# Experts of a soft mixture: one matmul for gate and up, and the gated rows sent to the tokens before the down projection

### What does this kernel compute?

```python
x = _layernorm(x, norm_g, norm_b)
se = _layernorm(slot_embeds, slot_g, slot_b) * scale
logits = jnp.einsum('bnd,esd->bnes', x, se)
dispatch = jax.nn.softmax(logits, axis=1)
combine = jax.nn.softmax(logits.reshape(x.shape[0], x.shape[1], -1), axis=-1)
slots = jnp.einsum('bnd,bnes->besd', x, dispatch)
gate = jax.nn.gelu(jnp.einsum('besd,edf->besf', slots, Wg) + bg[None, :, None, :], approximate=False)
up = jnp.einsum('besd,edf->besf', slots, Wu) + bu[None, :, None, :]
eout = jnp.einsum('besf,efo->beso', gate * up, Wd) + bd[None, :, None, :]
eout = eout.reshape(eout.shape[0], -1, eout.shape[-1])
return jnp.einsum('bns,bso->bno', combine, eout)
```

### What was edited?

Gate and up of a pair come from one product of 512 columns into one bank; for that the two weight tensors lie in one tile. The gated rows are no longer transposed: they are the stationary operand of a product with the combine weights, which gives the hidden features of the tokens, [feature, token], for each of the pair's two experts and two feature halves. The down product then works on the tokens. For the first six pairs the down weights are stationary, 32 columns each, in four column groups of bank 1, summed in PSUM over the pairs on top of the down bias, which eight small products put there ahead of the loop. That sum is copied to SBUF, and one product with a selection matrix adds its four groups and turns it into bank 0. For the last two pairs the tokens' features are stationary and the result goes straight to bank 0.

```diff
-HIDDEN_BANKS = (1,) * (PAIRS - 1) + (4,)
-UP_BUFFERS, EO_BUFFERS = 3, 4
+TURNED = PAIRS - 2
+GU_BUFFERS = 3
+TOKEN_BANKS = ((2, 3), (6, 7))
...
+        wgu = loaded[:, :].rearrange("p (s e f) -> p e s f", s=2, e=E1)
...
+            def copy_tokens(p):
+
+                act.wait_ge(s["gt_psum"], p + 1)
                 if p >= 2:
-                    act.wait_ge(s["eo_psum"], p - 1)
-                act.activation(hmid_t[:, p % 2, :], ps[:, HIDDEN_BANKS[p], 0:F1], ACT.Copy).then_inc(s["hmt_ready"], 1)
+                    act.wait_ge(s["y_psum"], p - 1)
+                first = TOKEN_BANKS[p % 2][0]
+                act.activation(g_tok[:, p % 2, :, :].rearrange("p (j k) n -> p j (k n)", j=2),
+                               ps[:, first:first + 2, 0:F1], ACT.Copy).then_inc(s["gt_ready"], 1)
...
             for p in range(1, PAIRS):
-                if p < PAIRS - 1:
-                    gelu(p)
-                if p == PAIRS - 2:
-                    gelu(p + 1)
-                copy_hidden(p - 1)
-            copy_hidden(PAIRS - 1)
+                gelu(p)
+                copy_tokens(p - 1)
+            copy_tokens(PAIRS - 1)
...
+                dve.scalar_tensor_tensor(out=gu[:, p % GU_BUFFERS, :, :].rearrange("p g f -> p (g f)"),
+                                         in0=ps[:, 4 + p % 2, :], scalar=d_sum[:, p:p + 1],
+                                         in1=bias[:, p, :, :].rearrange("p g f -> p (g f)"), op0=ALU.mult, op1=ALU.add)\
+                   .then_inc(s["gu_ready"], 1)
...
-            def add_down_bias(p):
-                dve.wait_ge(s["eo_psum"], p + 1)
-                if p >= EO_BUFFERS:
-                    dve.wait_ge(s["y_psum"], p - EO_BUFFERS + 1)
-                dve.tensor_tensor(eo[:, p % EO_BUFFERS, :], ps[:, 2 + p % 2, 0:OWN], bd[:, p, :], ALU.add)\
-                   .then_inc(s["eo_ready"], 1)
...
+            dve.wait_ge(s["y_psum"], TURNED)
+            dve.tensor_copy(yt, ps[:, 1, 0:N]).then_inc(s["yt_ready"], 1)
...
-                for bank, weight, done in ((4, wg, "g_psum"), (6, wu, "u_psum")):
-                    for j in range(2):
-                        ins = mm(ps[64 * j:64 * j + 64, bank + p % 2, 0:F1], slots_t[:, 2 * p + j, :],
-                                 weight[:, 2 * p + j, :], start=True, stop=True)
-                    ins.then_inc(s[done], 1)
-
-            def transpose_hidden(p):
+                for j in range(2):
+                    ins = mm(ps[64 * j:64 * j + 64, 4 + p % 2, :].rearrange("p (g f) -> p g f", g=2), slots_t[:, 2 * p + j, :],
+                             wgu[:, 2 * p + j, :, :], start=True, stop=True)
+                ins.then_inc(s["gu_psum"], 1)
+
+            def down_bias(p):
+
+                c = p % 4
+                mm(ps[32 * c:32 * c + 32, 1, 0:N], bd[:, p, :], combine_t[:, p, :], start=(p < 4), stop=False)
+
+            def to_tokens(p):
+
                 pe.wait_ge(s["hmid_ready"], p + 1)
-                if p >= 1 and HIDDEN_BANKS[p] == 1:
-                    pe.wait_ge(s["hmt_ready"], p)
-                for k in range(2):
-                    ins = tp(ps[:, HIDDEN_BANKS[p], k * 128:(k + 1) * 128], up[:, p % UP_BUFFERS, k * 128:(k + 1) * 128], ident)
-                ins.then_inc(s["hmt_psum"], 1)
-
-            def down(p):
-
+                if p == 0:
+                    pe.wait_ge(s["slots_ready"], 2)
                 if p >= 2:
-                    pe.wait_ge(s["eo_ready"], p - 1)
-                pe.wait_ge(s["hmt_ready"], p + 1)
+                    pe.wait_ge(s["gt_ready"], p - 1)
                 for k in range(2):
                     for j in range(2):
...
-            def back(p):
-
-                pe.wait_ge(s["eo_ready"], p + 1)
-                ins = mm(ps[:, 0, 0:OWN], combine_t[:, p, :], eo[:, p % EO_BUFFERS, :], start=(p == 0), stop=(p == PAIRS - 1))
+                        rows = slice(SLOTS * j, SLOTS * j + SLOTS)
+                        ins = mm(ps[:, TOKEN_BANKS[p % 2][j], k * N:(k + 1) * N],
+                                 gu[rows, p % GU_BUFFERS, 1, k * 128:(k + 1) * 128], combine_t[rows, p, :], start=True, stop=True)
+                ins.then_inc(s["gt_psum"], 1)
+
+            def down(p):
+
+                pe.wait_ge(s["gt_ready"], p + 1)
+                for c in range(4):
+                    e, k = 2 * p + c // 2, c % 2
+                    if p < TURNED:
+                        ins = mm(ps[32 * c:32 * c + 32, 1, 0:N], wd[:, e, k, :], g_tok[:, p % 2, c, :],
+                                 start=False, stop=(p == TURNED - 1))
+                    else:
+                        ins = mm(ps[:, 0, 0:OWN], g_tok[:, p % 2, c, :], wd[:, e, k, :],
+                                 start=(p == TURNED and c == 0), stop=(p == PAIRS - 1 and c == 3))
                 ins.then_inc(s["y_psum"], 1)
+
+            def gather():
+
+                pe.wait_ge(s["yt_ready"], 1)
+                mm(ps[:, 0, 0:OWN], yt, w["select"], start=False, stop=False)
...
+            for p in range(PAIRS):
+                down_bias(p)
             for p in range(PAIRS):
                 if p + 2 < PAIRS:
                     first_layers(p + 2)
-                transpose_hidden(p)
+                to_tokens(p)
                 if p >= 1:
                     down(p - 1)
-                if p >= 3:
-                    back(p - 3)
-            back(PAIRS - 3)
+            gather()
             down(PAIRS - 1)
-            back(PAIRS - 2)
-            back(PAIRS - 1)
```

More of the change, by code:

```diff
@@ L95 @@
 ln_psum ln_max combine_exp ls_psum ls_max dispatch_exp dt_psum dt_act dt_dve ct_psum ct_dve ct_act bias_in
-sl_psum slots_ready g_psum u_psum gate_in gate_ready up_ready hmid_ready hmt_psum hmt_ready eo_psum eo_ready y_psum
+sl_psum slots_ready gu_psum gu_ready gate_ready hmid_ready gt_psum gt_ready y_psum yt_ready
 out_ready out_saved
@@ L135, in build @@
         minus_half = sb("minus_half", [128, 8])
-        context = sb("context", [128, 2 * T])
+        loaded = sb("loaded", [128, 4 * T])
+        context = loaded[:, 0:2 * T]
         ctx_t = context[:, 0:T]
@@ L139, in build @@
         g_t = sb("g_t", [128, C, N])
-        early = sb("early", [128, 2 * T])
+        early = loaded[:, 2 * T:4 * T]
         mask0 = early[:, 0:T]
@@ L226, in build @@
         slots_t = lg[:, 2, 0:NS].rearrange("p (e n) -> p e n", e=E1)
-        eo = lg[:, 2, NS:NS + EO_BUFFERS * OWN].rearrange("p (s n) -> p s n", s=EO_BUFFERS)
-        gate, hmid_t = (weighted[:, 0, i * 2 * F1:(i + 1) * 2 * F1].rearrange("p (s f) -> p s f", s=2) for i in range(2))
-        up = weighted[:, 1, 0:UP_BUFFERS * F1].rearrange("p (s f) -> p s f", s=UP_BUFFERS)
+        yt = lg[:, 2, NS:NS + N]
+        g_tok = weighted[:, 0, 0:2 * 4 * N].rearrange("p (s c n) -> p s c n", s=2, c=4)
+        gu = weighted[:, 1, 0:GU_BUFFERS * 2 * F1].rearrange("p (s g f) -> p s g f", s=GU_BUFFERS, g=2)
         hid = lg[:, 0, 0:512]
@@ L495, in gelu @@
             def gelu(p):
[L496 to L501, removed]
+                act.wait_ge(s["gu_ready"], p + 1)
+                act.activation(gu[:, p % GU_BUFFERS, 0, :], gu[:, p % GU_BUFFERS, 0, :], ACT.Gelu).then_inc(s["gate_ready"], 1)
+            def copy_tokens(p):
+                act.wait_ge(s["gt_psum"], p + 1)
                 if p >= 2:
-                    act.wait_ge(s["eo_psum"], p - 1)
-                act.activation(hmid_t[:, p % 2, :], ps[:, HIDDEN_BANKS[p], 0:F1], ACT.Copy).then_inc(s["hmt_ready"], 1)
+                    act.wait_ge(s["y_psum"], p - 1)
+                first = TOKEN_BANKS[p % 2][0]
+                act.activation(g_tok[:, p % 2, :, :].rearrange("p (j k) n -> p j (k n)", j=2),
+                               ps[:, first:first + 2, 0:F1], ACT.Copy).then_inc(s["gt_ready"], 1)
             gelu(0)
@@ L820, in _ @@
                     step(dve.reciprocal(d_sum[:, :], d_sum[:, :]))
-            dve.wait_ge(s["bd_in"], 16)
             dve.wait_ge(s["bias_in"], 32)
@@ L825, in gate_and_up @@
             def gate_and_up(p):
[L827 to L838, removed]
+                dve.wait_ge(s["gu_psum"], p + 1)
+                if p >= GU_BUFFERS:
+                    dve.wait_ge(s["gt_psum"], p - GU_BUFFERS + 1)
+                dve.scalar_tensor_tensor(out=gu[:, p % GU_BUFFERS, :, :].rearrange("p g f -> p (g f)"),
+                                         in0=ps[:, 4 + p % 2, :], scalar=d_sum[:, p:p + 1],
+                                         in1=bias[:, p, :, :].rearrange("p g f -> p (g f)"), op0=ALU.mult, op1=ALU.add)\
+                   .then_inc(s["gu_ready"], 1)
             def by_gate(p):
                 dve.wait_ge(s["gate_ready"], p + 1)
-                dve.wait_ge(s["up_ready"], p + 1)
-                values = up[:, p % UP_BUFFERS, :]
-                dve.tensor_tensor(values, values, gate[:, p % 2, :], ALU.mult).then_inc(s["hmid_ready"], 1)
-            def add_down_bias(p):
-                dve.wait_ge(s["eo_psum"], p + 1)
-                if p >= EO_BUFFERS:
```

(52 more changed lines are left out.)

### What does the profiler show before the change?

How to read it: one execution, slowest core, us unless ns; L and a number is a source line. 1 busy time by engine, 2 the same in 40 slices (tenths; PEclk the granted TensorE clock), 3 DMA queues, 4 the chain that set the end, 5 groups by cost and what they waited for, 6 DMA issues and landing times.

```text
span 163.9 us, 2930 instructions; the slowest of 8 cores (160.2 to 163.9 us)
## 1 busy us (share of the span) xinstructions
PE 143.0 (87%) x1122; PEld 101.0 (62%) x1122; DVE 117.2 (71%) x244; ACT 86.9 (53%) x145; POOL 60.5 (37%) x66
## 2 busy tenths in 40 slices
PE   7899797196974999879999999999598985999994
PEld 7754496084964779546666666666465865555573
DVE  1355798857466457999999999999553445989751
ACT  3530795011540157699987989898811220964340
POOL 5400005614029400656667676666694101000000
PEclk9999999659696556999999999999999999999999
DMA  5999998776999989799200000000996000000000
GB/s 92 182 378 299 332 335 321 192 192 124 214 144 162 144 128 120 240 411 299 104 4 0 0 4 0 2 2 4 192 192 132 0 0 0 0 0 4 0 0 10
DMA packets 3806, 20.32 MB, mean 124 GB/s; under 512 B 624, under 2 KB 880, under 8 KB 2800
## 3 DMA queue, kind: packets, MB, share of 16 engines
q1 hardware_dynamic: 3792, 20.13, 50.3%
HBM read 18.54 MB, written 1.59 MB: 123 GB/s over the span
## 4 chain that ended last, share of the span: by engine, by line
PE 64%; DVE 14%; issue 9%; DMA 7%; ACT 2%; POOL 1%; SPq 1%; POOLq 0%; DVEq 0%; ACTq 0%
PE ps L1048 17%; PE ps L1067 9%; DMA early<-in_mask 7%; PE ps L885 6%; PE ps L1029 5%; DVE xn L541 4%; PE ps L1163 4%; PE ps L1010 3%; PE ps L934 2%; DVE lg L722 2%; PE ps L1172 2%; PE ps L1183 2%; PE ps L1190 2%; POOL rstd L304 1%; DVE xb L632 1%
## 5 line engine op out<-in xcount | busy, mean ns | idle before, releaser
L349 POOL TENSOR_TENSOR weighted<-pc,g_t 128x512 f32<-128x512 f32 x30 | 37.8, 1282 | 26.6 <-ACT pc L440 26.6
L722 DVE CUSTOM_DVE_ANT_0 lg<-ps,mask 128x2048 f32<-128x2048 f32 x16 | 36.6, 2291 | 5.2 <-PE ps L1029 4.8
L431 ACT ACTIVATE lg<-lg,cols 128x2048 f32<-128x2048 f32 x16 | 32.1, 2006 | 8.2 <-DVE cols L722 8.1
L1048 PEld LDWEIGHTS ps<-start,lg 128*128 128x128 f32 x256 | 27.7, 141 | 12.6 <-issue 7.5
L1048 PE MATMUL ps<-start,lg 128*128 128x128 f32 x256 | 34.7, 280 | 0.9 <-ACT lg L431 0.9
L732 DVE TENSOR_TENSOR weighted<-ps,g_t 128x512 f32<-128x512 f32 x34 | 21.7, 683 | 2.9 <-PE ps L1048 2.9
L885 PE MATMUL ps<-ones 128*128 128x128 f32 x116 | 21.0, 346 | 1.0 <-POOL ones L306 1.0
L885 PEld LDWEIGHTS ps<-ones 128*128 128x128 f32 x116 | 19.8, 260 | 2.6 <-issue 1.6
L1067 PE MATMUL ps<-weighted,v 128*32 128x256 f32 x256 | 16.7, 384 | 0.0
L440 ACT ACTIVATE pc<-ps 128x512 f32<-128x512 f32 x30 | 16.2, 584 | 0.9 <-PE ps L1048 0.9
L304 POOL TENSOR_TENSOR rstd<-ve,minus_half 128x1 f32<-128x1 f32 x6 | 3.3, 546 | 27.2 <-DVE ve L537 27.2
(11 more groups left out here) (231 smaller groups left out, 224.5 us busy)
## 6 DMA issues: line engine op xcount, KB each, us to landing
keys_space<-k_dram SPq DMA_DIRECT2D x2, 1152.0 KB
early<-in_wu SPq DMA_DIRECT2D x1, 2048.0 KB, 31.2
context<-in_wg SPq DMA_DIRECT2D x1, 2048.0 KB, 38.0
keys_space<-in_bgu SPq DMA_DIRECT2D x2, 1024.0 KB, 10.6
k_dram<-saved SPq DMA_DIRECT2D x6, 256.0 KB, 4.2
context<-in_ctx_t SPq DMA_DIRECT2D x2, 512.0 KB, 8.6
early<-in_mask SPq DMA_DIRECT2D x2, 512.0 KB, 9.7
context<-in_ctx_r SPq DMA_DIRECT2D x1, 1024.0 KB, 12.7
```

Of the source, the lines that this page charges most:

```text
L349: pool.tensor_tensor(weights[i // 2 % 2][:, 4 * q:4 * q + 4, i % 2, :], pc[:, n % COPIES, :].rearrange("p (c n) -> p c n", c=4), g_t[:, 4 ...
L431: act.activation(ring[i % 3], ring[i % 3], ACT.Exp, bias=mn[:, i % 3:i % 3 + 1], scale=-1.0, accum_out=den1[:, i:i + 1]).then_inc(s["exp_r ...
L722: dve.tensor_tensor_reduce(ring[i % 3], ps[:, 0:4, :].rearrange("p a n -> p (a n)"), mask1[:, :], 1.0, FAR, ALU.add, ALU.min, mn[:, i % 3: ...
L1048: ins = tp(ps[:, bank, n * 128:(n + 1) * 128], ring[i % 3][:, c * 128:(c + 1) * 128], ident)
```

### What were the times without the change?

| | before |
|---|---|
| median of 2 runs | 166.91 us (165.58 to 168.23) |
| the profiled execution's own time | 166.07 us |
| span of its slowest core | 163.9 us |
| spans of the 8 cores | 160.2 to 163.9 us |
| TensorE busy over the span | 143.0 us, 87% |
| VectorE busy | 117.2 us, 71% |
| ScalarE busy | 86.9 us, 53% |
| GpSimd busy | 60.5 us, 37% |
| granted TensorE clock in the loop over the pairs | 1.00 |

### What was expected?

TensorE was taken to set the pace where the change acts: +0.7 us up to the last first layers and about +0.7 us in the tail, together +1.4 us, gave 168.3 us, range 166.6 to 171.8.

### Did it help?

The edit cost 1.3% of the run time.

| | before | changed |
|---|---|---|
| median | 167.18 us (42 runs) | 168.35 us (43 runs) |
| ratio | | 1.0131, 95% interval 1.0104 to 1.0159 |
| spans of the 8 cores in the profile | 160.2 to 163.9 us | 162.5 to 166.0 us |
| TensorE busy | 143.0 us | 139.3 us |
| VectorE busy | 117.2 us | 115.4 us |

The medians are over all runs, the ratio over those alone in which no die ran slow, so it is larger than the quotient of the medians (1.0070, or 1.17 us).

What follows compares the result with a forecast made beforehand.

Steps and rivals of the forecast that it cites:

- TensorE bounds the loop, and VectorE's savings buy nothing: Later steps: the chain runs through TensorE alone, 2.07 us a pair; VectorE waits 0.73 us, so its lighter work gains nothing.
- The 64-row float32 products overlap: Gated rows to tokens: four 64-row products cost the stream of two, 0.43 us, plus 0.16 to start: 0.59 against 0.37.
- without the overlap: Strongest way to a clearly slower kernel: 0.43 us more for each of eight pairs, 171.7 us; slower by over 2% 0.29.
- A full step of 1.87 us: Later steps on TensorE: gate and up 0.98, products to the tokens 0.59, down product 0.30; 1.87 us instead of 2.07.
- the first three: Early steps, which had no return to the tokens to save: about 1.62 us before, each to lose 0.25 us.
- 0.3 us for the bias products ahead: Ahead of the loop: the eight down bias products add 0.3 us to the sum up to the last first layers.
- 0.7 us for the two direct down products and the gather: At the end: two untransposed down products at about 1.0 us each and the gather's 0.25 make the tail about 0.7 longer.

### Why the prediction of a slightly slower kernel was right

The forecast was 168.3 us in a range of 166.6 to 171.8, most likely within 2%; measured were 168.35 us and a ratio of 1.0131. That the time was met to 0.05 us is luck: the sum behind it was 1.4 us and the medians differ by 1.2 us, but the ratio and the traces say 2.2. In the following, S is the stretch from the first layers of the first pair to the last instruction of VectorE, 17.28 us before and 19.52 changed.

**The main cause.** Sending the gated rows to the tokens before the down projection (the token-first part) gives TensorE more to do, and in all full steps TensorE alone sets the pace. Added up over the eight pairs, with the durations that the groups have in the two chains, the products to the tokens take 2.4 us more than the transposes did, the down products (six in column groups and two direct) 1.2 us more than the old eight, the bias products 0.6 and the gather 0.2 us; the eight returns to the tokens that went had taken 2.6 us. That is 1.8 us more. With gate and up merged but the old way down (and ScalarE in the changed kernel's order), S was 17.76 us; the token-first part adds the other 1.76 us of 2.24. (That this equals the 1.8 is helped by two small parts that cancel: gate and up took 0.12 us longer in two early steps, and 0.24 us of the bias products hid behind VectorE.) With the merge undone and the token-first part kept S was 19.81 us (0.29 of it more than the changed kernel, where a copy out of shared banks held TensorE). With the products to the tokens issued twice it was 22.84 us, so that nearly all of 8 x 0.44 us came through.

**TensorE bounds the loop, and VectorE's savings buy nothing.** Right in the full steps, where VectorE's wait for TensorE went from 0.73 to 0.93 us, and wrong at the two ends of the loop. That the merge could cost time, since VectorE begins only after all 512 columns, was not in the sum: with the old way down it is 0.48 us of S, 0.26 at the head and 0.22 behind it. In the changed kernel, too, TensorE stands idle for VectorE, for 0.18 us ahead of the seventh pair's products.

**The 64-row float32 products overlap, so the kernel is not clearly slower.** Right, and it decided the outcome: without the overlap 3.4 us were forecast on top, and 3.32 us more on S, by issuing these products twice, made the kernel 2.8% slower than the one before. The four products of a pair take 0.65 us, and a second set of four only 0.44 us, where two products of 128 rows take 0.49 us by an estimate from two of 512 columns that took 1.96 us. The Trainium skill, in "TensorEngine Tiling (Array Packing)", section "Gotcha 1: PSUM Pressure", says that different row tiles write to different PSUM banks and cannot access one bank at the same time. The changed kernel's two halves write to two banks and did overlap; no run here put both into one.

**A full step of 1.87 us.** This step of the sum was mis-sized: it is 2.01 us. The terms were 0.98, 0.59 and 0.30 us and measured 1.01, 0.65 and 0.35. For the products to the tokens the stream was right (0.43 forecast, 0.44 measured) and the fixed part of the group was taken too small: 0.65 us less 0.44 leaves 0.21 us, where 0.16 was assumed. For gate and up a gain of 0.03 us by the halved number of instructions was assumed, and there was none. Against the old 2.07 us a step thus gained 0.06 us and not 0.20, while the first three, which had no return to the tokens yet, lost 0.27, 0.39 and 0.39 us instead of 0.25 each. In the latter two the products to the tokens make 0.28 of that and gate and up, in 1.01 us where they had taken 0.89, the other 0.12. From the first to the sixth pair's product that comes to 9.70 us for 8.77, +0.93 where +0.35 was forecast.

**0.3 us for the bias products ahead.** Right for these products, though the head lost more. The head of S, up to the first pair's transposes or products to the tokens, grew by 0.58 us (4.04 to 4.62). The bias products take 0.57 us on TensorE; without them the head was 4.30 us, so 0.3 us is theirs, as forecast, but only because the rest hides behind VectorE, which the forecast did not have. The remaining 0.26 us is VectorE's later start, for which the sum had nothing.

**0.7 us for the two direct down products and the gather.** Right in size, by luck: from the sixth pair's product to the end it went from 4.48 to 5.20 us, +0.72, but the forecast's own terms do not add up to 0.7. Three products to the tokens at 0.59, two grouped down products at 0.30, two direct ones at 1.0 and the gather at 0.25 are 4.6 us, against 4.3 us of TensorE's chain before: +0.3. What was missing is in longer products to the tokens (0.65, 0.72 and 0.65 us), longer grouped products (0.35 each) and the 0.18 us of waiting for VectorE. The two direct products took 1.01 and 0.91 us, as forecast from the weight loads of the old return. Yet they are not a plain loss: with all eight pairs in column groups S was 19.34 us, only 0.18 less, because the copy of the last tokens, VectorE's copy and the gather then stand in line.

The sum is 0.58 + 0.93 + 0.72 = 2.23 us, which is what S grew by.

### What carries over to other kernels?

Where one engine sets the pace of a loop, add up that engine's time per step before and after, and look at the others only at the loop's head and end: fewer instructions on VectorE (0.93 us of 2.01 idle now) and a removed return of 0.34 us gained only 0.06 us a step once products of 0.65 us stood in the place of transposes of 0.37, and the head, the early steps and the end lost 2.35 us. Count the steps in which the removed work was not there: three early steps had no return and lost 0.27 to 0.39 us each, where a late one gained 0.06. And price a merge of two products by when its first reader may start: in the old form, with two banks a pair, it cost 0.48 us; in the form that was short of banks it paid for itself by the bank that it freed.

### What did the runs show of the hardware?

Weight loads of 128 columns, eight each, in the changed kernel, from its timeline: first of 64 rows on alternating halves of the array, then of all 128 rows.

```profile
154.65 0.52 PEld L1167 LDWEIGHTS ps<-lg,weighted 64*128 64x128 f32 x8 [0.81 <-DVE weighted L840]
...
161.57 0.97 PEld L1180 LDWEIGHTS ps<-saved,weighted 128*128 128x128 f32 x8
```

Eight 64-row loads took 0.52 us and eight 128-row loads 0.97 us. One load alone took the same in both forms, 186 and 191 ns in the mean:

```profile
L1167 PEld LDWEIGHTS ps<-lg,weighted 64*128 64x128 f32 x64 | 4.2, 186 | 5.5 <-DVE weighted L840 5.5
L1180 PEld LDWEIGHTS ps<-saved,weighted 128*128 128x128 f32 x16 | 1.9, 191 | 0.1
```

So it is not that a load of half the rows is shorter: the loads of the two halves overlap. The Trainium skill, in "TensorE: Matmul & The Clock Gate", section "LDWEIGHTS (loading the stationary operand)", gives a load's time by its columns alone, as P / 1.2 ns. Worked out from that page, an estimate for eight such loads in a row is 0.85 us: the 128-row loads come near it, and the 64-row ones lie well below it, because two row groups load side by side. For one load by itself the trace agrees with the page that rows do not matter.

With gate and up merged and all else as before, the granted clock of TensorE fell from 1.00 to 0.50 (2.4 to 1.2 GHz) near the end on four of the eight cores, 1.7 us after TensorE had waited 0.60 us for ScalarE's copy (figures of core 1). The other four had the same wait of 0.60 us and kept the clock. Core 1, by stretches of 1 us (length, then busy time of PE, PEld, DVE, ACT and POOL, then the clock):

```profile
157.00:158.00 1.00, 0.74 (x11) 0.56 (x11) 0.30 (x1) 0.41 (x2) 0.00 (x0) 1.00 0.00 0
158.00:159.00 1.00, 1.00 (x15) 0.79 (x13) 0.19 (x1) 0.44 (x2) 0.00 (x0) 0.97 0.00 0
159.00:160.00 1.00, 1.00 (x6) 0.94 (x8) 0.19 (x1) 0.04 (x1) 0.00 (x0) 0.50 0.02 8
```

On those cores S was 19.11 to 19.28 us instead of 18.21: the fall cost 0.9 to 1.1 us, as much as the merge in this form. With ScalarE's order changed as well, the clock still fell on two cores, after 5 us in each of which TensorE was busy for 0.88 us or more, and S was 18.17 and 18.26 us there instead of 17.76. So the 0.60 us wait is neither enough for the fall nor needed for it. In the kernel before and the changed one S had its full clock on all eight. Why four cores lost the clock and four with the same instructions kept it was not settled.
